# Pairwise bilinear products: written-out tile order, 16 of 70 additions of a quarter as accumulating transfers

### What is the reference?

```python
# r_inputs: (2048, 40, 64) f32; param: (64, 780, 64) f32, one 64x64 matrix for each pair i < j of 40
p = inputs[:, rowidx]          # (2048, 780, 64)
q = inputs[:, colidx]          # (2048, 780, 64)
out = jnp.einsum('bie,fie,bif->bi', p, param, q)   # (2048, 780)
```

### Which lines change?

The tile order of a quarter is a written-out string of kinds instead of a computed even spread. 16 of a quarter's 70 fold tiles (8 pairs of neighbours) are "sent": their two products go to buffers `front` and `back`, and one transfer of 1 MB issued by GpSimd adds `back` to `front`, in the place of two GpSimd additions. In the second tile of each pair, the second slot's product is not VectorE's: ScalarE copies the slot out of PSUM and GpSimd multiplies. Sent tiles enter a group of sums at least 16 slots after their pair is complete. Groups of sums are placed by a small model of how far TensorE leads; ScalarE's reductions by a budget of time rather than four to a slot. Several rings of buffers become shallower to make room for `front` and `back`.

```diff
 CHUNKS = BATCH // CH
 RING = 4
 GROUP = 5
-WSLOTS = 6
+WSLOTS = 5
 MOVING = 14
-MULT = 10
-LOW = 12
-HIGH = 5
-BPROD = 3
+MULT = 8
+LOW = 10
+HIGH = 3
+BPROD = 4
 WB = 2
 XN = 5
 TILES = 4
-LAG = 10
-OWN = 4
+LAG = 7
+LATEST = 13
+AHEAD = 6
+LEAST = -1
+OWN = 3
 WARM = 4
-OUTS = 3
+OUTS = 2
 SPILL = 2
-REDUCE = 4
+SENT = 8
+SETS = 2
+SENT_LAG = 16
+SPILLED_PARTS = (1,)
+SLOT_ROOM = 15
+COPY = 17
+MOST = 24
 BEHIND = 5
-STORE_SUMS = 34
-STORE_BATCH = 44
+STORE_SUMS = 24
+STORE_BATCH = 34
 FOLD_PAIRS = [5, 8, 11, 14, 16, 18]
 BATCH_PAIRS = [a for a in range(4, N // 2) if a not in FOLD_PAIRS]
 NB = CH // P
+KINDS = ("FFFbbFFbFFFboFobFbbFFoFFFbFFbFobFbFFFbbFFbFoFbFbFobbFFFFFbboFFFFb"
+         "obFFbFFbFFFbbobFFbbFoFFFFbFFbFobFbFbFoFFFbFFbFbFboFbFFbFFFoo")
 def chunk_tiles():
...
             if m > 1 or 2 * q + a not in BATCH_PAIRS]
     batch = [("batch", a, b) for a in BATCH_PAIRS for b in range(NB)]
     own = [("own", d, k) for d in range(NQ // 2) for k in range(3)]
-    end = own[-2:]
-    slots = 2 * len(fold) + len(batch) + len(own)
-    due = [(6 + (slots - 16) * i / len(batch), tile) for i, tile in enumerate(batch)]
-    due += [(10 + (slots - 20) * i / len(own[:-2]), tile) for i, tile in enumerate(own[:-2])]
-    due.sort(key=lambda d: d[0])
-    out, at = [], 0
-    while fold or due:
-        if due and (not fold or at >= due[0][0]):
-            out.append(due.pop(0)[1])
-        else:
-            out.append(fold.pop(0))
-        at += 2 if out[-1][0] == "fold" else 1
-    return out + end
+    tiles = {"F": iter(fold), "b": iter(batch), "o": iter(own)}
+    return [next(tiles[kind]) for kind in KINDS]
 CHUNK = chunk_tiles()
...
 VS = FIRST_SLOT[NT]
-FOLDS = [KIND[:j].count("fold") for j in range(len(ALL) + 1)]
+CHUNK_FOLDS = [j for j in range(NT) if KIND[j] == "fold"]
+TWOS = [(2 * i + 1) * (len(CHUNK_FOLDS) // 2) // (2 * SENT) for i in range(SENT)]
+SENT_TILES = [ch * NT + CHUNK_FOLDS[2 * t + part] for ch in range(CHUNKS) for t in TWOS for part in range(2)]
+SENT_NO = {j: i for i, j in enumerate(SENT_TILES)}
+FOLDS = [sum(KIND[i] == "fold" and i not in SENT_NO for i in range(j)) for j in range(len(ALL) + 1)]
 BATCHES = [KIND[:j].count("batch") for j in range(len(ALL) + 1)]
 BATCH_TILES = [j for j in range(len(ALL)) if KIND[j] == "batch"]
-SPILLED = [j for j, (_, (kind, d, k)) in enumerate(ALL) if kind == "own" and j < len(ALL) - 2]
-SPILLED_SLOTS = [FIRST_SLOT[j] for j in SPILLED]
+SPILLED = [j for j, (_, (kind, d, k)) in enumerate(ALL) if kind == "own" and j < len(ALL) - 2
+           or j in SENT_NO and SENT_NO[j] % 2 in SPILLED_PARTS]
+SPILLED_SLOTS = [LAST_SLOT[j] for j in SPILLED]
 SPILLS = [sum(i < j for i in SPILLED) for j in range(len(ALL) + 1)]
 BY_DVE = [v - sum(s < v for s in SPILLED_SLOTS) for v in range(FIRST_SLOT[-1] + 1)]
...
 NGH = -(-(VS - len(BATCH_PAIRS) * NB) // GROUP)
-SUMMED = [j for j in range(len(ALL)) if KIND[j] != "batch"]
+READY = [LAST_SLOT[SENT_TILES[SENT_NO[j] | 1]] + SENT_LAG if j in SENT_NO else LAST_SLOT[j] for j in range(len(ALL))]
+SUMMED = sorted([j for j in range(len(ALL)) if KIND[j] != "batch"], key=lambda j: READY[j])
 PLACE = {j: i for i, j in enumerate(SUMMED)}
+LOW_TILES = [j for j in SUMMED if j not in SENT_NO]
+LOW_NO = {j: i for i, j in enumerate(LOW_TILES)}
 NGROUPS = len(SUMMED) // TILES
 assert len(SUMMED) % TILES == 0
...
 def pe_order():
-    out, g = [], 0
+    out, g, lead = [], 0, 0
     for v in range(FIRST_SLOT[-1]):
         out.append(("slot", v))
-        if g < NGROUPS and v >= LAST_SLOT[SUMMED[g * TILES + TILES - 1]] + LAG:
-            out.append(("sums", g))
-            g += 1
+        lead = max(lead + (0 if v in SPILLED_SLOTS else 4) - 3, LEAST)
+        if g < NGROUPS:
+            behind = v - READY[SUMMED[g * TILES + TILES - 1]]
+            if behind >= LAG and lead >= AHEAD or behind >= LATEST:
+                out.append(("sums", g))
+                lead = max(lead - 7, LEAST)
+                g += 1
     return out + [("sums", h) for h in range(g, NGROUPS)]
...
         wT = sb("wT", [P, WSLOTS, GROUP * P])
         low = sb("low", [P, LOW, 2, CH])
         high = sb("high", [P, HIGH, 2, CH])
+        front = sb("front", [P, SETS, 2, 2, CH])
+        back = sb("back", [P, SETS, 2, 2, CH])
         bprod = sb("bprod", [P, BPROD, 2, CH])
         b_out = sb("b_out", [P, 2, NB, 16])
         spill = sb("spill", [P, SPILL, 2, CH])
...
         spill_ready = sem("spill_ready")
         spill_prod_ready = sem("spill_prod_ready")
         fold_ready = sem("fold_ready")
+        back_added = [sem(f"back_added{i}") for i in range(SETS)]
         reduced = sem("reduced")
         sums_done = sem("sums_done")
         sums_out = sem("sums_out")
...
             return ch * len(BATCH_PAIRS) + BATCH_PAIRS.index(pair)
         def low_of(j):
-            return low[:, PLACE[j] % LOW, :, :]
+            if j in SENT_NO:
+                return front[:, SENT_NO[j] // 2 % SETS, SENT_NO[j] % 2, :, :]
+            return low[:, LOW_NO[j] % LOW, :, :]
+        def back_of(j):
+            return back[:, SENT_NO[j] // 2 % SETS, SENT_NO[j] % 2, :, :]
+        def twice(row):
+            return row.unsqueeze(1).broadcast_to([P, 2, CH])
         def sums_before_low(j):
-            return (PLACE[j] - LOW) // TILES + 1 if PLACE[j] >= LOW else 0
+            if j in SENT_NO:
+                old = (SENT_NO[j] // 2 - SETS) * 2
+                return PLACE[SENT_TILES[old + 1]] // TILES + 1 if old >= 0 else 0
+            return PLACE[LOW_TILES[LOW_NO[j] - LOW]] // TILES + 1 if LOW_NO[j] >= LOW else 0
         block = ctx.enter_context(nc.Block())
...
                 mm.then_inc(t_ready, 1)
             def wait_summands(tiles):
-                pe.wait_ge(prod_ready, BY_DVE[LAST_SLOT[tiles[-1]] + 1])
-                for j in tiles:
-                    if j in SPILLED:
-                        pe.wait_ge(spill_prod_ready, SPILLS[j] + 1)
-                pe.wait_ge(fold_ready, FOLDS[tiles[-1] + 1])
+                pe.wait_ge(prod_ready, max(BY_DVE[LAST_SLOT[j] + 1] for j in tiles))
+                added = [j for j in tiles if KIND[j] == "fold" and j not in SENT_NO]
+                spilled = [j for j in tiles if KIND[j] == "own" and j in SPILLED]
+                if added:
+                    pe.wait_ge(fold_ready, FOLDS[added[-1] + 1])
+                if spilled:
+                    pe.wait_ge(spill_prod_ready, SPILLS[spilled[-1]] + 1)
+                for n in sorted({SENT_NO[j] // 2 for j in tiles if j in SENT_NO}):
+                    pe.wait_ge(back_added[n % SETS], 16 * (n // SETS + 1))
             def sums(g):
                 tiles = SUMMED[g * TILES:(g + 1) * TILES]
...
             for t in range(2):
                 dve.memset(pick2[64 * t:64 * t + 64, 32:33], 1.0).then_inc(const_ready, 1)
-            def twice(row):
-                return row.unsqueeze(1).broadcast_to([P, 2, CH])
             def wait_low_free(j):
                 if sums_before_low(j):
                     dve.wait_ge(sums_done, sums_before_low(j))
...
                     product(v, low_of(j), twice(mult[:, n % MULT, 0, :]))
                     if j == 0:
                         dve.wait_ge(mult_ready[0], 16)
-                    if f >= HIGH:
-                        dve.wait_ge(fold_ready, f - HIGH + 1)
-                    product(v + 1, high[:, f % HIGH, :, :], twice(mult[:, n % MULT, 1, :]))
+                    if j in SENT_NO and j not in SPILLED:
+                        product(v + 1, back_of(j), twice(mult[:, n % MULT, 1, :]))
+                    elif j not in SENT_NO:
+                        if f >= HIGH:
+                            dve.wait_ge(fold_ready, f - HIGH + 1)
+                        product(v + 1, high[:, f % HIGH, :, :], twice(mult[:, n % MULT, 1, :]))
                 elif kind == "batch":
                     n, i = ch * NB + b, BATCHES[j]
                     dve.wait_ge(x_nat_ready[n % XN], 16 * (n // XN + 1))
...
                     pool.wait_ge(sums_done, sums_before_low(j))
             for j, (ch, (kind, a, b)) in enumerate(ALL):
-                if j in SPILLED:
+                if kind == "own" and j in SPILLED:
                     n = own_no(ch, a, b)
                     pool.wait_ge(own_ready[n % OWN], 16 * (n // OWN + 1))
                     pool.wait_ge(spill_ready, SPILLS[j] + 1)
                     wait_low_free(j)
                     pool.tensor_tensor(low_of(j), spill[:, SPILLS[j] % SPILL, :, :], xo[:, n % OWN, :, :],
                                        ALU.mult).then_inc(spill_prod_ready, 1)
+                elif j in SENT_NO:
+                    if j in SPILLED:
+                        n = mult_no(ch, b)
+                        pool.wait_ge(mult_ready[n % MULT], 16 * (n // MULT + 1))
+                        pool.wait_ge(spill_ready, SPILLS[j] + 1)
+                        wait_low_free(j)
+                        pool.tensor_tensor(back_of(j), spill[:, SPILLS[j] % SPILL, :, :], twice(mult[:, n % MULT, 1, :]),
```

(20 more changed lines are left out.)

### Where does the old version spend its time?

How to read it: one execution, slowest core, us unless ns; L and a number is a source line. 1 busy time by engine, 2 the same in 40 slices (tenths; PEclk the granted TensorE clock), 3 DMA queues, 4 the chain that set the end, 5 groups by cost and what they waited for, 6 DMA issues and landing times.

```text
span 860.4 us, 38584 instructions
## 1 busy us (share of the span) xinstructions
PE 850.4 (99%) x15208; PEld 282.7 (33%) x15208; DVE 822.2 (96%) x731; ACT 751.0 (87%) x5264; POOL 794.8 (92%) x342
## 2 busy tenths in 40 slices
PE   8999999999999999999999999999999999999997
PEld 3333333334333333333233333333333333333332
DVE  7999999999999999999899999999999999999996
ACT  2999999998489999999758999999966999998995
POOL 5999999989999999999999989898999999989996
PEclk9999999999999999999999999999999999999999
DMA  9854564569555557557936655645994666544612
GB/s 346 310 197 148 180 223 166 188 235 329 204 182 197 174 165 239 180 170 246 344 131 207 214 189 171 231 136 168 314 306 147 196 201 213 186 161 160 223 62 94
DMA packets 69734, 174.99 MB, mean 203 GB/s; under 512 B 12849, under 2 KB 13105, under 8 KB 69553
## 3 DMA queue, kind: packets, MB, share of 16 engines
q1 hardware_dynamic: 69264, 172.00, 58.6%
q10 hardware_dynamic: 288, 0.52, 0.2%
HBM read 126.62 MB, written 45.88 MB: 200 GB/s over the span
## 4 chain that ended last, share of the span: by engine, by line
PE 96%; DVE 1%; POOL 1%; issue 1%; POOLq 0%; ACT 0%; DVEq 0%
PE ps L270 61%; PE ps L308 18%; PE ps L282 16%; POOL low L405 1%; DVE low L360 1%; DVE high L360 1%; PE ps L318 0%; POOLq L164 0%; DVE bprod L360 0%; ACT o_blk L420 0%; DVE zeros L342 0%; DVEq L359 0%
## 5 line engine op out<-in xcount | busy, mean ns | idle before, releaser
L405 POOL TENSOR_TENSOR low<-low,high 128x1024 f32<-128x1024 f32 x280 | 661.5, 2386 | 59.2 <-DVE high L360 59.0
L431 ACT ACTIVATE bprod<-bprod 128x64 f32<-128x64 f32 x2560 | 612.8, 248 | 0.0
L270 PE MATMUL ps<-moving,wT 64*32 64x512 f32 x9920 | 587.1, 591 | 2.3 <-DMA wT<-w 0.8
L431 ACT ACTIVATION_READ_ACCUMULATOR bprod<-bprod 128x1 f32 x2560 | 498.7, 195 | 0.0
L360 DVE TENSOR_TENSOR low<-ps,mult 128x1024 f32<-128x1024 f32 x280 | 339.8, 1214 | 18.0 <-PE ps L270 18.0
L360 DVE TENSOR_TENSOR high<-ps,mult 128x1024 f32<-128x1024 f32 x280 | 339.6, 1213 | 5.7 <-PE ps L270 5.7
L270 PEld LDWEIGHTS ps<-moving,wT 64*32 64x32 f32 x9920 | 185.7, 106 | 360.6 <-issue 210.9
L360 DVE TENSOR_TENSOR bprod<-ps,x_nat 128x1024 f32<-128x1024 f32 x160 | 194.2, 1214 | 6.8 <-PE ps L282 6.7
L282 PE MATMUL ps<-wB,moving 64*32 64x512 f32 x2560 | 173.1, 591 | 0.3
L308 PE MATMUL ps<-low,pick 64*32 64x512 f32 x2720 | 166.4, 593 | 2.2 <-POOL low L405 0.8
L420 ACT ACTIVATE o_blk<-ps 128x1024 f32<-128x1024 f32 x85 | 86.9, 1023 | 77.4 <-PE ps L308 76.9
(11 more groups left out here) (6 smaller groups left out, 0.6 us busy)
## 6 DMA issues: line engine op xcount, KB each, us to landing
out<-o_blk SPq DMA_DIRECT2D x85, 512.0 KB, 5.2
wT<-w SPq DMA_DIRECT2D x123, 320.0 KB, 5.3
xo<-xd SPq DMA_DIRECT2D x60, 512.0 KB, 6.2
moving<-xv SPq DMA_DIRECT2D x79, 256.0 KB, 6.6
mult<-xm SPq DMA_DIRECT2D x35, 512.0 KB, 7.0
wB<-wb SPq DMA_DIRECT2D x40, 256.0 KB, 2.9
x_nat<-xn SPq DMA_DIRECT2D x16, 256.0 KB, 6.4
out_b<-b_out SPq DMA_DIRECT2D x40, 32.0 KB, 3.7
```

What stands on the lines that cost most here:

```text
L270: mm = pe.matmul(ps_slot(v)[c:c + 32, u, :], wT[rows, g % WSLOTS, col:col + 32], moving_of(ch, pairs[u])[rows, :], start=True, stop=True)
L405: pool.tensor_tensor(low_of(j), low_of(j), high[:, FOLDS[j] % HIGH, :, :], ALU.add).then_inc(fold_ready, 1)
L431: act.activation(products, products, ACT.Copy, accum_out=b_out[:, n % 2, b, e:e + 1]).then_inc(reduced, 1)
```

### How fast was the old version?

| | before |
|---|---|
| median of 3 runs | 862.56 us (862.48 to 863.67) |
| profiled execution | 862.32 us, its span 860.4 us |
| PE busy | 850.4 us (99%) |
| DVE busy | 822.2 us (96%) |
| POOL busy | 794.8 us (92%) |
| ACT busy | 751.0 us (87%) |
| DMA | 174.99 MB, mean 203 GB/s; main queue 58.6% of 16 engines |

### What happened to the run time?

New time over old: 0.9743, so faster.

| | before | changed |
|---|---|---|
| median | 862.52 us | 840.74 us (837.54 to 843.62, 4 runs) |
| ratio | | 0.9743, 95% interval 0.9708 to 0.9778 |
| profiled span | 860.4 us | 836.4 us |
| PE / weight loads busy | 850.4 / 282.7 us | 827.2 / 339.2 us |
| DVE busy | 822.2 us | 789.7 us |

A forecast was written before the change was run, and what follows sets the result against it. TensorE and VectorE were taken to limit the kernel alternately, with TensorE's 817 us the only floor afterwards. From 862.6 us, 15 us of mutual waiting and 3 us at the end came off: about 845 us, 80% range 835 to 862 us.

The forecast's parts named there:

- VectorE's relief: On VectorE: 32 products of 1.13 us fewer, 36 us less, 816 to 780 us, leaving TensorE's 817 us the only floor.
- ScalarE's busy time: On ScalarE: 32 more copies of 1.01 us take it from 751 to about 783 us, below TensorE's floor.
- The waiting to be won: Between TensorE and VectorE over the slots: about 20 us lost waiting for each other, 15 us expected back.
- TensorE's last slot: In the kernel before: ends near 840 us, against 817 us at TensorE's free pace.
- The end: After the slots: four GpSimd additions, 9.41 us, hold the last sums; this queue about 3 us shorter.
- the way to the other side: On the DMA engines: 32 transfers of 1 MB each hold TensorE up 1 us, about 877 us; chance of slower 0.15.
- The margin of 23 slots or more: From product to its sum: at least 23 slots, over 20 us, which a transfer must fill entirely before it hurts.

### Why was the prediction right in its sum, and which of its steps were not?

**The outcome, 845 us forecast and 840.7 us measured, with the cause that was named, VectorE's relief, as one half of it.** The prediction said that VectorE's products (1.13 us each) and TensorE's slots (0.86 us each) hold each other up, and that 32 products fewer on VectorE give most of that waiting back. The main cause of the measured gain is this relief together with a schedule that lets it count; neither brought the gain alone. With the 32 products put back on VectorE the kernel took 858.6 us, 17.9 of the 21.8 us gained. The new schedule with nothing sent took 854.9 us. So two kernels with the new schedule and without the relief gained 3.7 and 7.3 us. TensorE's weight loads waited 233.9 us for VectorE before, 145.2 us after, and 205.3 us with the products put back (the ordinary gaps between loads are in these sums). The 1 MB transfers are what pays for the relief: with GpSimd doing these additions itself the kernel took 922.0 us. Freeing GpSimd alone is worth little, as in the run without the relief it waited 107 us for VectorE. One thing weakens the 17.9 us: the rule that places the sums counts the slots that ScalarE copies, so putting the products back also moved 45 of 85 groups of sums, 1.7 slots earlier by the mean. No run kept the places and put back the products.

**The step left out: the schedule.** The prediction treated the new order, the new places of the sums and ScalarE's budget as if they came for free, and its sum had no term for them. They are conditions of the gain. Put back in the changed kernel, each part loses most of the gain or more:

| part put back | median | lost |
|---|---|---|
| 32 products on VectorE | 858.6 us | 17.9 us |
| even order of tiles | 856.7 us | 16.0 us |
| sums at a fixed lag of 10 | 859.6 us | 18.8 us |
| sums at a fixed lag of 7 | 878.9 us | 38.1 us |
| four reductions to a slot | 863.6 us | 22.8 us |

The losses are not terms that can be added: the schedule without sent tiles gained 7.3 us, the sent tiles in the old order (with a fixed lag of 7 and four reductions to a slot) lost 14.7 us, and sent tiles and schedule together gained 21.8. The lag of the kernel before is 10, and from 7 to 10 the changed kernel gained 19.3 us, so those 14.7 us lost may be the short lag for the most part; that was not run. By the reasoning of the prediction, which counted only the totals of each engine, all these kernels with 690 products on VectorE and the transfers would have been forecast at about 845 us, and they took 856.7 to 878.9 us. That the forecast held is in part the luck that the change brought a fitting schedule with it.

**Why ScalarE's rule matters.** The prediction counted ScalarE's busy time, 751 to about 783 us, and called it no limit; the busy time was right (781.5 us). But ScalarE now frees 32 more PSUM positions, and one position in four held up stops TensorE. Four reductions take about 0.96 us (0.24 us from one start to the next in the trace of the kernel before), with a copy of 1.01 us on top, in a slot of 0.86 to 1.13 us. With four to a slot, ScalarE was 46% of the chain that ended last, in stretches such as 24 reductions in 5.74 us ahead of one copy; with the budget it is 0%, at 4.7 us more busy time. TensorE's weight loads waited 52.8 us for ScalarE with four to a slot, 7.8 us with the budget.

**The waiting to be won was mis-sized.** The prediction put TensorE's last slot near 840 us and the mutual waiting at 20 us, 15 of them to be won. It named no row for 840; the timeline shows slots running to about 851 us (the queue on GpSimd from 842.52 us on runs beside them). Up to VectorE's last product the change gained 25.5 us (853.75 to 828.29 us), not 15. An estimate from the same rows: after a start at 4.8 us, and with the last two groups of sums still to come, TensorE's free pace (946 x 0.86 us) would end the slots at 818 us. They ended near 851 us, so the waiting was about 33 us, not 20; in the changed kernel they ended near 826 us, and about 8 us of it are left.

**The end was wrong in sign.** Forecast was 3 us less; measured was 1.5 us more (6.6 to 8.1 us after VectorE's last product). GpSimd's queue at the end did become shorter, three additions instead of five, but 64 instead of 24 matmuls of sums remained behind it: before, 40 of the last 64 ran while VectorE and GpSimd were still at work. The two errors in size go opposite ways, 10.5 us more won in the slots and 4.5 us less at the end, so the sum came out nearer than its terms; that too is luck.

**The transfers, the way to the other side, did not hold.** The margin of 23 slots or more, over 20 us, was never filled: they landed in a median of 10.1 us, at most 13.3. Cut to 32 KB each, they made the kernel 2.5 us faster by the medians (838.2 us), with intervals that overlap. The changed kernel's two runs at a granted clock of 1.000 took 837.5 and 838.2 us, as much as those with the cut transfers, so at that clock no cost is to be seen; whether the transfers have a part in its two slower runs is open. The other loads did get slower, 4.8 to 6.9 us for a block of weights. The Trainium skill says in "DMA: Bandwidth & Descriptors", section Issuing engines are not separate DMA queues, that transfers of all issuing engines run on the same 16 DMA engines and interleave; the two landing times agree.

**What stays open.** How the even order costs its 16.0 us was only argued. Counted in the program's order, 34 of its 85 groups of sums stand within two places of a slot that ScalarE copies, against 20 in the changed kernel; both give VectorE nothing to do, and it waited about 14 us more (49.5 against 35.2 us). With fixed lags of 10 and 7 the count is 31 and 37, where 18.8 and 38.1 us were lost, so the count goes with the losses only roughly, and no run varied such neighbourhoods alone. The shallower rings of buffers were never put back alone.

The changed kernel's own runs spread over 6 us: 837.5 and 838.2 us at a mean granted clock of 1.000, 843.2 and 843.6 us at 0.998. Its trace is of a run at 1.000. A trace at 0.998, that of the kernel with the even order, shows where the clock fell: TensorE stood idle for 3.14 us near the end, waiting for GpSimd's last addition, and in the next 3 us the granted clock was 0.52, near the lower of its two levels (1.2 and 2.4 GHz). The last 64 matmuls took 5.4 us there, against 3.7 us in the changed kernel's trace, where TensorE had stood idle for 2.26 us and the clock stayed at 1.00. That would be 1.7 of the 6 us; the rest is open.

### What carries over to other kernels?

When two engines alternate as the limit, shifting work off the slower one pays only if the engines that take it release the shared buffers on time: look at what stands ahead of a releasing copy in its engine's queue, not at that engine's busy total (four reductions to a slot cost 22.8 us at 4.7 us less busy time). Place work that feeds no consumer (here the sums) late enough that its inputs are done (a fixed lag of 10 instead of 7 slots gained 19.3 us) and, as far as the waits here tell, where the consumer has a backlog. Test a change of several parts by putting each back and by trying each half: here the halves gave -7.3 and +14.7 us, and the whole -21.8. Where a part of the schedule is computed from another, compare the program's order too: here putting back the products moved 45 of 85 groups of sums.

### What did the runs show of the hardware?

An accumulating transfer from SBUF to SBUF took the DMA engines 20.1% of the span for 33.56 MB, ordinary transfers 57.4% for 172 MB: 0.60 against 0.33% per MB, 1.8 times as much. Cut to rows of 64 bytes (32 KB each), the same 32 transfers took 4.0% for 1.05 MB, 3.8% per MB. Its issue took GpSimd 0.88 us.

GpSimd's additions look slower in the changed kernel (mean 2554 ns, 2386 before), but their starts are no further apart. Its timeline:

```profile
309.06 2.68 POOL L459 TENSOR_TENSOR low<-low,high 128x1024 f32<-128x1024 f32 x1
311.41 2.66 POOL L442 TENSOR_TENSOR low<-spill,xo 128x1024 f32<-128x1024 f32 x1
313.75 9.62 POOL L459 TENSOR_TENSOR low<-low,high 128x1024 f32<-128x1024 f32 x4
```

2.35 us lie between two starts, less than either record: the records overlap, and the pace comes from the starts. In the kernel in which VectorE kept its products, with the same transfers, the mean was 2386 ns, so the transfers as such are not what lengthens them; what does is open.
